# A direct head for a fused attention and convolution kernel: keys written in place, GpSimd setting the added rows, and a shift of the first buffers in memory

**Profile.** How to read it: one execution, slowest core, us unless ns; L and a number is a source line. 1 busy time by engine, 2 the same in 40 slices (tenths; PEclk the granted TensorE clock), 3 DMA queues, 4 the chain that set the end, 5 groups by cost and what they waited for, 6 DMA issues and landing times. The chain is left out here.

```text
span 1934.5 us, 39547 instructions
## 1 busy us (share of the span) xinstructions
PE 1871.5 (97%) x15232; PEld 1612.9 (83%) x15232; DVE 1707.4 (88%) x2375; ACT 1415.8 (73%) x2787; POOL 896.5 (46%) x616
## 2 busy tenths in 40 slices
PE   6899999999999999999999999999999999999991
PEld 2798988889998999999988888889899999874440
DVE  7788988989998889999998889899999998867788
ACT  5777777778877777788777777788777777653335
POOL 5444444444444444444444444444444445259941
PEclk7899999999999999999999999999999999999996
DMA  7111211111211211122112110122110112335019
GB/s 226 32 44 57 66 32 44 33 65 49 75 50 60 62 41 41 32 74 92 60 49 71 32 39 21 37 80 65 33 32 31 32 33 79 110 124 214 1 45 389
DMA packets 57516, 133.33 MB, mean 69 GB/s; under 512 B 9840, under 2 KB 9840, under 8 KB 56432
## 3 DMA queue, kind: packets, MB, share of 16 engines
q1 hardware_dynamic: 57232, 130.71, 20.0%
q10 hardware_dynamic: 96, 0.10, 0.0%
HBM read 84.45 MB, written 33.62 MB: 61 GB/s over the span
## 5 line engine op out<-in xcount | busy, mean ns | idle before, releaser
L847 POOL CAST Ph<-P 128x1024 fp32r<-128x1024 f32 x496 | 712.0, 1436 | 902.2 <-ACT P L555 902.2
L566 ACT ACTIVATE scw<-scw,nb 128x512 f32<-128x512 f32 (+1 forms) x988 | 655.8, 664 | 286.5 <-DVE nb L658 286.3
L658 DVE TENSOR_REDUCE nb<-scw 128x1 f32<-128x512 f32 (+1 forms) x988 | 680.2, 689 | 143.2 <-PE scw L439 139.6
L457 PE MATMUL accb<-Ph,xh 64*128 64x512 f32 x2048 | 801.6, 391 | 0.0
L457 PE MATMUL acct<-Ph,xh 64*128 64x512 f32 x2048 | 798.1, 390 | 1.3 <-ACT tb L576 1.3
L457 PE MATMUL accb<-Ph,xl 64*128 64x512 f32 x2048 | 794.6, 388 | 0.0
L457 PE MATMUL acct<-Ph,xl 64*128 64x512 f32 x2048 | 794.3, 388 | 0.0
L668 DVE TENSOR_TENSOR Pl<-P,Ph 128x1024 fp32r<-128x1024 f32 x512 | 627.5, 1226 | 17.2 <-ACT Ph L560 13.1
L457 PE MATMUL acct<-Pl,xh 64*128 64x512 f32 x2048 | 632.8, 389 | 0.0
L457 PE MATMUL accb<-Pl,xh 64*128 64x512 f32 x2048 | 630.9, 388 | 0.0
L555 ACT ACTIVATE P<-ee 128x1024 f32<-128x1024 f32 x512 | 526.1, 1028 | 80.3 <-PE ee L430 72.9
(11 more groups left out here) (175 smaller groups left out, 1276.9 us busy)
## 6 DMA issues: line engine op xcount, KB each, us to landing
wk<-xt SPq DMA_DIRECT2D x32, 512.0 KB, 4.1
xres<-x SPq DMA_DIRECT2D x32, 512.0 KB, 3.7
x<-xres SPq DMA_DIRECT2D x32, 512.0 KB, 2.7
xr<-x SPq DMA_DIRECT2D x24, 512.0 KB, 8.7
out<-xr SPq DMA_DIRECT2D x24, 512.0 KB, 5.0
R<-rd SPq DMA_DIRECT2D x32, 256.0 KB, 3.2
xn<-x SPq DMA_DIRECT2D x16, 512.0 KB, 13.2
An<-x SPq DMA_DIRECT2D x12, 512.0 KB, 5.5
```

The source lines that it names most:

```text
L457: return pe.matmul(to[:, :], w[rows, g * GM + k, c * 128:(c + 1) * 128], p[rows, s, k * QC:(k + 1) * QC], start=g == 0 and i == 0, stop=g ...
L566: nc.scalar.activation(to, to, ACT.Exp, bias=nb[:, t % 2, w:w + 1], accum_out=bsum[:, t % 2, w:w + 1]).then_inc(bsum_done, 1)
L658: nc.vector.tensor_reduce(nb[:, t % 2, w:w + 1], of, AX.X, ALU.max, negate=True).then_inc(nmax_done, 1)
L847: nc.gpsimd.tensor_copy(Ph[:, e % RP, :], P[:, e % 2, :]).then_inc(ph_done, 1)
```

**Old kernel.**

- time, median of 3: 1938.33 us (1935.78 to 1940.4)
- profiled execution: 1936.63 us, span 1934.5 us
- TensorE matmul busy: 1871.5 us, 97% of the span
- VectorE busy: 1707.4 us, 88%
- ScalarE busy: 1415.8 us, 73%
- GpSimd busy: 896.5 us, 46%

**Task.**

```python
x: (4, 256, 64, 64)          # B, C, H, W;  N = H * W = 4096
xf = x.reshape(B, C, N)
f = einsum('kc,bcn->bkn', w1, xf) + b1[None, :, None]      # 16 features
energy = einsum('bkn,bkm->bnm', f, f)
attention = softmax(energy, axis=-1)
x = x + 0.1 * einsum('bcm,bnm->bcn', xf, attention)
# second layer: 3x3 convolution of sign(x) with alpha * sign(w), batch norm, + x
```

**Modification.**

- Memory: 384 bytes are left free ahead of `T0`, and the padded `al` behind the buffers shared with the convolution takes 192 bytes for 64, so that `xn`, `An`, `Bn`, `fw`, `tab`, `wk` and `T0` start 384 bytes later and all behind `al` 512 bytes later.
- The projection weights hold `w1` three times side by side. The first two pieces are projected onto partitions 64 to 111 as 48 rows at once. ScalarE copies them, and VectorE splits them straight into `T0` and `U[0]`, in place of copies by DMA.
- The third and fourth piece, and the four after them, are projected in pairs as before, but between later scan steps; all eight pieces have buffers of their own at the start (two in `P`).
- GpSimd sets the zeros of `U` and the ones of `T`, in place of VectorE, and splits the last three of 16 parts of `x` between the first attention steps.
- Nine matmuls on a zeroed buffer run before the first projection.
- The first tile's shift rows are transposed and sent apart from its row sums; the order of the first loads changes, and two are issued by ScalarE.

```diff
-LINE = 64
+XQ = 8
+SKIP = 384
+LINE = 192
...
+        sb("skip", [128, SKIP // 4], F32)
         with nc.sbuf_tensor("T0", [128, N], F32R) as T0:
             pass
...
-        HEAD_F = {0: (0, 1, 2), 4: (3,)}
-        HEAD_HL = {0: (0, 1), 2: (2,), 4: (3,)}
+        HEAD_F = {0: (0,), 2: (1,), 4: (2,), 6: (3,)}
+        HEAD_COPY = {0: (0,), 1: (1,), 4: (2,), 7: (3,)}
+        HEAD_HL = {0: (0,), 2: (1,), 5: (2,), 9: (3,)}
...
+            def project_rows(j):
+                pe.wait_ge(xp_in[j], 16)
+                for c in range(CT):
+                    mm = pe.matmul(acc_t[j][S0:S0 + KE, :], w1s[:, c, :], xp[j][:, c, :], start=c == 0, stop=c == CT - 1)
+                mm.then_inc(f_filled, 1)
...
+            pe.wait_ge(idle_set, 1)
+            for k in range(9):
+                pe.matmul(accb[:, 0:512], idle[:, 0:128], idle, start=True, stop=True)
...
-            def first_rows():
-                act.wait_ge(hl_done, 1)
-                act.wait_ge(zero_done, 2)
-                for to, at in ((0, 0), (1, 0), (2, 1)):
-                    act.dma_start(U[0][S0 + to * KF:S0 + (to + 1) * KF, :].bitcast(F32),
-                                  hl[0][at * KF:(at + 1) * KF, :]).then_inc(us_in[0], 16)
-
+            def copy_rows(j):
+                act.wait_ge(f_filled, j + 1)
+                nc.scalar.activation(Fp[j][S0:S0 + KE, :], acc_t[j][S0:S0 + KE, :], ACT.Identity,
+                                     bias=col[S0:S0 + KE, 0:1]).then_inc(first_copied if j == 0 else fp_done, 1)
...
+            def split_rows(j):
+                rows = slice(S0, S0 + KE)
+                if j == 0:
+                    dve.wait_ge(first_copied, 1)
+                else:
+                    dve.wait_ge(fp_done, 1)
+                nc.vector.tensor_copy(f1[j][rows, :].bitcast(F32R), Fp[j][rows, :]).then_inc(first_rounded, 1)
+                dve.wait_ge(first_rounded, j + 1)
+                if j == 0:
+                    dve.wait_ge(zero_done, 2)
+                    dve.wait_ge(ones_done, 1)
+                    nc.vector.scalar_tensor_tensor(U[0][rows, :], f1[0][rows, :], col[rows, 2:3], Fp[0][rows, :],
+                                                   ALU.mult, ALU.add)
+                nc.vector.scalar_tensor_tensor(T[0][rows, j * QC:(j + 1) * QC], f1[j][rows, :], col[rows, 1:2],
+                                               Fp[j][rows, :], ALU.mult, ALU.add).then_inc(keys_set, 1)
...
+            def shift_columns(t):
                 dve.wait_ge(shift_h, t + 1)
                 nc.vector.tensor_copy(sr[:, 0:QT], sh[:].bitcast(F32))
-                nc.vector.tensor_tensor(sr[:, QT:2 * QT], negm[:], sh[:].bitcast(F32), ALU.subtract)
+                last = nc.vector.tensor_tensor(sr[:, QT:2 * QT], negm[:], sh[:].bitcast(F32), ALU.subtract)
+                if t == 0:
+                    last.then_inc(shift_set, 1)
+                    dve.wait_ge(shift_set, 1)
+                    nc.vector.transpose(rows_0[:], sr[:]).then_inc(shift_done, 1)
...
-            for k in range(2):
-                nc.vector.memset(U[k][:, :].bitcast(F32), 0.0).then_inc(zero_done, 1)
-            for k in range(2):
-                nc.vector.memset(T[k][:, :].bitcast(F32), 1.0).then_inc(ones_done, 1)
...
+            for k in range(2):
+                nc.gpsimd.memset(U[k][:, :].bitcast(F32), 0.0).then_inc(zero_done, 1)
+                pool.wait_ge(zero_done, k + 1)
+            for k in range(2):
+                nc.gpsimd.memset(T[k][:, :].bitcast(F32), 1.0).then_inc(ones_done, 1)
+                pool.wait_ge(ones_done, k + 1)
...
-            for h in range(2 * XG):
+            for h in range(2 * XG - 3):
                 lower_x(h)
...
+                if 0 <= e < 3:
+                    lower_x(2 * XG - 3 + e)
...
-    w1r = np.zeros((C, FQ), f32)
-    cols = np.zeros((128, 2), f32)
+    w1r = np.concatenate([w1.T] * 3, axis=1)
+    cols = np.zeros((128, 3), f32)
+    cols[S0 + 2 * KF:S0 + 3 * KF, 2] = -1.0
```

More of the change, by code:

```diff
@@ L132, in attention @@
         den = sb("den", [128, QT], F32)
-        col = sb("col", [128, 2], F32)
+        col = sb("col", [128, 3], F32)
+        rows_0 = sb("rows_0", [128, 32], F32)
         Fp = [xn[:, 1, k * FW:(k + 1) * FW] for k in range(2)]
@@ L137, in attention @@
         hl = [xn[:, 1, (4 + k) * FW:(5 + k) * FW] for k in range(2)]
-        w1s = xn[:, 1, 6 * FW:6 * FW + CT * FQ].rearrange("p (c k) -> p c k", c=CT)
+        w1s = xn[:, 1, 6 * FW:6 * FW + CT * KE].rearrange("p (c k) -> p c k", c=CT)
         xp = [t[:, k * 2048:(k + 1) * 2048].bitcast(F32).rearrange("p (c n) -> p c n", c=CT)
@@ L141, in attention @@
         xp += [t[:, 0:1024].rearrange("p (c n) -> p c n", c=CT) for t in (fw, tab)]
+        xp += [P[:, k, :].rearrange("p (c n) -> p c n", c=CT) for k in range(2)]
+        idle = Pl[:, 0, 0:512]
         landed = [wk[:, :, :, :, :].rearrange("p c k x o -> p (c k x o)")[
@@ L155, in attention @@
         zero_done = sem("zero_done")
-        xp_in = [sem(f"xp_in{k}") for k in range(XP)]
+        xp_in = [sem(f"xp_in{k}") for k in range(XQ)]
+        idle_set = sem("idle_set")
+        first_copied = sem("first_copied")
+        first_rounded = sem("first_rounded")
+        keys_set = sem("keys_set")
+        shift_set = sem("shift_set")
+        shift_done = sem("shift_done")
         f_filled = sem("f_filled")
@@ L209, in unit_at, with bank_of, bank_due, energy_at @@
             return t, 2 * j + half, i
-        HEAD_F = {0: (0, 1, 2), 4: (3,)}
-        HEAD_HL = {0: (0, 1), 2: (2,), 4: (3,)}
+        HEAD_F = {0: (0,), 2: (1,), 4: (2,), 6: (3,)}
+        HEAD_COPY = {0: (0,), 1: (1,), 4: (2,), 7: (3,)}
+        HEAD_HL = {0: (0,), 2: (1,), 5: (2,), 9: (3,)}
+        def bank_of(u):
+            return wide[u % 3] if u < UE else wide[u % 2 * 2]
+        def bank_due(u):
+            return u - 2 if u <= UE else u - 1
+        def energy_at(n):
+            return n + 2 if n >= 0 else {-4: 0, -2: 1}.get(n, -1)
+        def slot(s):
+            return s if s < XQ else (s - XQ) % XP
+        def slot_due(s):
+            return 16 if s < XQ else 16 * ((s - XQ) // XP + (2 if (s - XQ) % XP < XQ else 1))
+        def ts_due(s, h):
+            return 64 * (s // 2 + (s % 2 or h > 0))
+        def us_due(t):
+            return 48 * (t // 2 + t % 2)
         def parts(s):
@@ L253, in load_piece @@
             def load_piece(s):
-                if s >= XP:
-                    sp.wait_ge(f_filled, s - XP + 1)
+                if s >= XQ:
+                    sp.wait_ge(f_filled, max(s - XP + 1, XQ))
                 b, sl = divmod(s, SL)
-                sp.dma_start(xp[s % XP], xb[b, :, :, sl * 512:(sl + 1) * 512]).then_inc(xp_in[s % XP], 16)
+                sp.dma_start(xp[slot(s)], xb[b, :, :, sl * 512:(sl + 1) * 512]).then_inc(xp_in[slot(s)], 16)
             def load_xt(m):
@@ L273, in f_rows @@
                 b, k = divmod(s, FU)
-                sp.wait_ge(ones_done, 2)
-                sp.wait_ge(hl_done, 2 * s + h + 1 if s < FU else parts(s))
+                if b < 2:
+                    sp.wait_ge(ones_done, b + 1)
+                sp.wait_ge(hl_done, 2 * s + h if s < FU else parts(s) - 1)
                 for j in (2 * h, 2 * h + 1):
@@ L285, in e_rows @@
                     sp.wait_ge(e_done, (b - 1) * CH * G)
+                else:
+                    sp.wait_ge(ones_done, b + 1)
+                if s == 0:
+                    sp.wait_ge(keys_set, 2)
                 for h in range(2):
-                    sp.wait_ge(ts_in[s % 2][h], 64 * (s // 2 + 1))
+                    sp.wait_ge(ts_in[s % 2][h], ts_due(s, h))
                 at = slice(FJ * k * 512, FJ * (k + 1) * 512)
@@ L295, in scan_rows @@
                 if t < 2:
-                    sp.wait_ge(hl_done, 1)
-                    sp.wait_ge(zero_done, 2)
+                    sp.wait_ge(keys_set, 2)
                 else:
-                    sp.wait_ge(ts_in[s % 2][q % FJ // 2], 64 * (s // 2 + 1))
+                    sp.wait_ge(ts_in[s % 2][q % FJ // 2], ts_due(s, q % FJ // 2))
                 if t >= 2:
@@ L302, in scan_rows @@
                     sp.wait_ge(ue_in[t % 2], 16 * (t // 2))
[L303 to L306, removed]
                 for to, at in ((0, 0), (1, 0), (2, 1)):
                     sp.dma_start(U[t % 2][S0 + to * KF:S0 + (to + 1) * KF, :].bitcast(F32),
-                                 src[row + at * KF:row + (at + 1) * KF, s]).then_inc(us_in[t % 2], 16)
+                                 T[b % 2][S0 + at * KF:S0 + (at + 1) * KF, q * QC:(q + 1) * QC].bitcast(F32)
+                                 ).then_inc(us_in[t % 2], 16)
             def energy_rows(t):
-                sp.wait_ge(us_in[t % 2], 48 * (t // 2 + 1))
+                if t == 0:
+                    sp.wait_ge(keys_set, 1)
+                else:
+                    sp.wait_ge(us_in[t % 2], us_due(t))
                 if t >= 2:
@@ L317, in shift_rows, with sum_rows @@
             def shift_rows(t):
```

(123 more changed lines are left out.)

**After the run.** New time over old: 0.9911, so faster.

The kernel after takes 1921.76 us (median of 4 runs, 1920.49 to 1922.14), the kernel before 1939.37 us beside it (median of 4, 1935.78 to 1940.84). The ratio is 0.9911, 95% interval 0.9894 to 0.9928: faster by about 17 us. The two profiled executions differ by 14.5 us in span (1934.5 and 1920.0 us); the profiled execution of before took 1936.63 us, less than the median of its runs.

What follows compares the result with a forecast made beforehand. The prediction took TensorE in the attention as the bound. From 1938.3 us it took 12.6 for the images and 7 for the head, 1918.7, with a little for memsets leaving VectorE, 1918 us; range 1909 to 1929.

Steps and rivals of the forecast that it cites:

- Images 0 and 2 are slow because of T0's offset; aligning it is worth 6.3 us in each: Attention: T0 lies 128 bytes off a multiple of 512; moving it takes both images from 416.6 to 410.3 us, 12.6 us together.
- The head gives 7 us: Before the attention: direct VectorE writes into T and U, dummy matmuls, early loads and earlier shift rows save 7 us.
- The shift rows, sent earlier, help: Head: sending the shift rows earlier is counted within the 7 us saved, with no size of its own.
- Dummy matmuls shorten the first projections by 1 to 2 us: Head: dummy matmuls ahead may shorten the first two projections, 3.63 us, by 1 to 2 us.
- GpSimd, given the memsets and the late x tiles, delays the attention: First attention steps held up some 10 us while T0 stays slow for another reason, giving 1948 us; slower given 0.04.

**Why the prediction was right in its time and wrong in one of its two terms.**

The main cause of the measured gain is the address of the key buffer `T0`. Before, it lay 128 bytes past a multiple of 512; the images that read it took 421.1 us each where the second image took 414.2. With `T0` on a multiple of 512 they take 413.1 and 414.0 us, 8.0 and 7.1 us less, and that makes the 14.5 us between the two profiled spans, together with 0.7 us less from the last image's end on, where the convolution lies, and 1.4 us lost in the head. Moving the memory alone, with the old head, gave 1922.48 us against 1921.76 us for the whole change; all of the change but the memory gave 1937.57 us, the time of the kernel before (ratio 1.0001, interval 0.9991 to 1.0011).

- *Images 0 and 2 are slow because of T0's offset; aligning it is worth 6.3 us in each.* Right in mechanism, too small in size: 8.0 and 7.1 us. The estimate came from counts of matmuls in windows of 200 us, and the fast pace was taken as the mean of the second and fourth image (1752 and 1742); the fourth stayed at 1746 after, while the others reached 1752 to 1755. With 1752 alone the same sum gives 7.5 us. The ends of the images before, read from the accumulator copies, give 6.9 us directly (421.1 less 414.2). That it is the offset and not the place was open in the trace. It is shown by putting `T1` 128 bytes off in the new kernel: images 1 and 3 then took 421.1 and 416.6 us in place of 414.1 and 408.5, and the total was 1937.21 us.
- *Which reads suffer* was not in the prediction. With the energies' weight loads shifted to aligned columns and the scan still off, image 0 took 413.9 us in place of 420.9 and image 2 took 415.3 in place of 421.2. So the loads of `T` as weights are most of the loss, 7.0 and 5.9 us, and the streaming of `T` in the scan about 1 us in each image, close to the scatter between executions. The Trainium skill, "SBUF — State Buffer", section "Operand start alignment", says that an operand must start at a multiple of its element size; 128 bytes off satisfies that for 4-byte values. Here the energy matmul took 400 ns at that offset and 386 ns at a multiple of 256 or 512 bytes, so the legal address was not the fast one.
- *The head gives 7 us.* This step failed; the head gave nothing. One execution each, the first product came at 61.4 and 62.5 us with the old head and at 62.3 to 63.3 with the new one. The parts that were priced add up to some 4 to 5 us (5.3 for the copies taken out, less 2.5 for new work, plus 1 to 2 for dummy matmuls); the rest stood on the early loads and the shift rows, without a number. The first part came true: the first scan started at 12.8 us in place of 17.8, 5.1 us earlier. But not all of the 5.3 us ahead of the old first scan was a wait. TensorE waited for 2.8 of them; before that, from 10.4 to 15.1 us, it projected the third to sixth piece. The new order puts six of the eight pieces between the scans, 3.6, 1.9 and 3.2 us of TensorE's time, where the old one had two, 3.4 us. The first of these pairs also ran slower there: the third and fourth piece took 3.63 us at a granted clock of 0.50 (1.2 GHz), where before the change they took 2.50 us at 1.00 (2.4 GHz). Ahead of that, TensorE had been busy from 1.3 to 9.2 us and idle until the first scan. So the lead was used up: from the first scan to the eleventh (34.4 us against 35.4) VectorE, which reduces each scan, was busy for 13.7 of 21.6 us, where before it was busy for 14.3 of 17.6. The thirteenth scan, having waited 3.1 us for rows of `T`, starts at 39.7 us against 37.7. The first product came at 62.8 us against 61.4. Copying and splitting the last pair earlier removed that wait and brought the first product to 61.4 us, still no gain.
- *The shift rows, sent earlier, help.* They were ready 3.9 us earlier (transposed at 46.7 us in place of 50.7), but the first energies still waited 1.84 us for them, against 1.96 before. Where the last pair was split earlier this wait was gone too, and the first product still came at 61.4 us.
- *Dummy matmuls shorten the first projections by 1 to 2 us.* The time did not change: the first two pieces took 3.71 us after and 3.63 us before. Each matmul took 606 ns on average in place of 1057, at a granted clock of 1.00 in both; but the two pieces were projected one after the other onto the same columns, where before two ran beside each other, and that took the gain back. That the dummies made the single matmul faster is likely but not shown; no run leaves them out, nor tells whether they brought the fall of the clock to 0.50 forward.
- *GpSimd, given the memsets and the late x tiles, delays the attention.* This way to a slower kernel did not come about: `T0` did not stay slow, and the profile shows no wait of TensorE for GpSimd's `x` tiles. The memsets did hold up VectorE once: the first cast took 1.78 us where its like took 0.42, and it ended at 10.1 us, 0.3 us after the memset of `T1`. The Trainium skill, "SBUF — State Buffer", section "Who interferes with whom", says that VectorE in a two-port mode and GpSimd lock each other out of a shared port pair; this row agrees with that, and no run here took the memset away to test it.

The terms of the forecast were 12.6 us for the images and 7 us for the head; measured were 15.1 and -1.4 us. That the total came so close, 1918 against 1921.76 us, is in part luck: the first term was too small and the second too large. Not explained is why the runs of the kernel before scatter over 5 us (1935.8 to 1940.8) and those of the kernel after over 2 us.

**What to carry to other kernels.**

Where TensorE is busy throughout, compare the pace of stages that do the same work on different buffers, by their ends and by instructions in equal windows; a difference that goes with the buffer points to its address. Put TensorE's operands, those loaded as weights first of all, at offsets that the traces show to be fast: here multiples of 256 and 512 bytes were, and 128 bytes past a multiple of 512 was not. Before counting a gap ahead of an instruction as saved, see what the other engines and the same engine do in it, and where that work goes.

**What the runs showed of the hardware that was not expected.**

An operand's offset slows more than its own instructions. Two energies in each step take 14 ns longer, one scan pair 6 ns each (400 and 392 ns against 386), some 40 ns for a step if all of it showed; the images lost 8.0 and 7.1 us in 128 steps, 62 and 55 ns a step. Matmuls that do not read the operand at all slow too: six pairs of product matmuls took 0.230 us each in a slow image and 0.227 in a fast one. Over the 12 product pairs of a step that is some 40 ns, an estimate from these two stretches. How the loss passes from the energies to the matmuls around them is not shown. Whether the matmuls on the two halves of the array start together or alternate is not it: both occur in the fast image 0 of the kernel after.
